# A 56x56 MetaFormer block on eight cores: a new order of work, PSUM banks from a table, and nine norm tiles centred on VectorE instead of TensorE

### What is the reference?

```python
x = x + _L0_conv_ref(_ln_c(x), L0_conv_W)          # channel norm; each image's channels scaled by a small circuit's output
t = _to_tokens(x)                                  # 3136 tokens of 64 channels per image
t = t + _L0_ffn_ref(_ln_t(t), gate_w, gate_b, W1, b1, W2, b2)
x = _from_tokens(t, x)
x = x + _L1_conv_ref(_ln_c(x), w1, b1, ..., w4, b4)  # four 1x5 / 5x1 convolutions with signs as weights
t = _to_tokens(x)
t = t + _L1_ffn_ref(_ln_t(t), mask, wr, br, w1, b1, w2, b2)
x = _from_tokens(t, x)

# _L0_ffn_ref: top 2 of 8 experts by softmax; all experts computed, weighted by cw
def step(acc, params):
    w1, bb1, w2, bb2, we = params
    h = jax.nn.gelu(xf @ w1 + bb1, approximate=False)      # 64 -> 128
    y = h @ w2 + bb2                                       # 128 -> 64
    return (acc + we[:, None] * y, None)

# _L1_ffn_ref: the 1567 tokens of an image with the largest routing weight go through a 64 -> 256 -> 64 MLP
weights = (jnp.einsum('bsd,do->bso', x, wr) + br)[..., 0]
_, idx = jax.lax.top_k(weights, k)
```

### Which lines change?

Three things change together. (1) `TIMETABLE`, and with it the order of every engine's queue: `tc`, `up`, `down` and the rest stand at other places, `fdown` is two stages (one for each hidden half) that can have other stages between them, and there are 23 filler matmuls (`idle`) in place of 33. (2) Each stage's PSUM bank is read from a table (`HOMES`); a stage that uses one half of a two-bank pair waits for the users of the other half through `PARTNER`. (3) For the nine of the 28 norm tiles that are named by `DVE_CENTRED`, `tc` is four plain transposes, and a new stage `centre` on VectorE sums the 64 channels of each token and subtracts the mean, in PSUM. (`centre` and its code are in the kernel before; its list was empty.) Besides, the routing weights are laid as 4 segments of 784 pixels, so that no row of the search is padding.

```diff
-SEGS, SLOTS = 4, 2
+SEGS = 4
+SEG = PIX // SEGS
+PARTS = (slice(0, T), slice(T, SEG))
...
+    "centre": {
+        (2, 5): 55.56, (2, 6): 62.12, (3, 0): 92.36, (3, 1): 100.76, (3, 2): 119.47, (3, 3): 129.42, (3, 4): 135.9,
+        (4, 0): 146.59, (4, 1): 157.99,
+    },
...
     "down": {
...
-        (4, 7): 130.66, (5, 0): 131.57, (5, 1): 132.47,
-        (5, 2): 133.37, (5, 3): 134.27, (5, 4): 138.65, (5, 5): 143.46, (5, 6): 144.36, (5, 7): 145.26, (6, 0): 153.98,
...
+        (4, 2): 107.45,
+        (4, 3): 108.25, (4, 4): 110.96, (4, 5): 111.76, (4, 6): 113.61, (4, 7): 115.46, (5, 0): 116.27, (5, 1): 121.33,
...
     "up": {
...
-        (4, 3): 110.63, (4, 4): 111.58, (4, 5): 113.06, (4, 6): 117.44, (4, 7): 121.78, (5, 0): 122.73, (5, 1): 126.39,
...
+        (4, 3): 102.99, (4, 4): 103.85, (4, 5): 106.5, (4, 6): 109.15, (4, 7): 110.01, (5, 0): 112.66, (5, 1): 114.51,
...
     "fdown": {
-        (0,): 214.63, (1,): 170.04, (2,): 206.15, (3,): 203.04, (4,): 196.93, (5,): 193.82, (6,): 210.21,
+        (0, 0): 161.52, (0, 1): 176.53, (1, 0): 182.88, (1, 1): 184.73, (2, 0): 173.2, (2, 1): 175.05, (3, 0): 195.7,
+        (3, 1): 198.05, (4, 0): 203.44, (4, 1): 204.38, (5, 0): 191.99, (5, 1): 200.4, (6, 0): 187.08, (6, 1): 189.43,
     },
...
-DVE_CENTRED = []
+DVE_CENTRED = [(2, 5), (2, 6), (3, 0), (3, 1), (3, 2), (3, 3), (3, 4), (4, 0), (4, 1)]
...
+HOMES = {
...
+    "down": {
+        "O0": [(0, 0), (0, 2), (0, 4), (0, 5), (0, 7), (1, 1), (1, 3), (1, 5), (1, 7), (2, 1), (2, 3), (2, 5),
...
             def turn(*stage):
 
-                b = BANK[stage]
-                need(pe, s_free[b], TURN[stage])
-                if stage[0] == "up" and TURN[stage] == first_up[b]:
-                    pe.wait_ge(s_free[b + "b"], sum(BANK[s] == b + "b" for s in BANK))
+                need(pe, s_free[BANK[stage]], TURN[stage])
+                if stage in PARTNER:
+                    other, uses = PARTNER[stage]
+                    need(pe, s_free[other], uses)
...
                 elif name == "fdown":
-                    k, = piece
-                    turn(*stage)
-                    for h in range(F_HALVES):
-                        done(pe, "fup", k, h)
-                        for i in range(2):
-                            last = pe.matmul(flat(*stage)[C * i:C * i + C, 0:T], FW2[:, h, :], G[:, HIDDEN["fgelu", k, h] % G_RING, i, :],
-                                             start=h == 0, stop=h == F_HALVES - 1)
-                    last.then_inc(s_full[BANK[stage]], 1)
+                    k, h = piece
+                    if h == 0:
+                        turn(*stage)
+                    done(pe, "fup", k, h)
+                    for i in range(2):
+                        last = pe.matmul(flat(*stage)[C * i:C * i + C, 0:T], FW2[:, h, :], G[:, HIDDEN["fgelu", k, h] % G_RING, i, :],
+                                         start=h == 0, stop=h == F_HALVES - 1)
+                    if h == F_HALVES - 1:
+                        last.then_inc(s_full[BANK[stage]], 1)
```

More of the change, by code:

```diff
@@ L33 @@
 CO = C // 4
-SEGS, SLOTS = 4, 2
-assert SEGS * SLOTS >= CHUNKS
+SEGS = 4
+SEG = PIX // SEGS
+PARTS = (slice(0, T), slice(T, SEG))
+assert SEG % TL == 0
 TRIES = P // SEGS // IMG
@@ L120 @@
     "acc": {
[8 rows of a table removed]
[8 rows of a table added]
     },
     "back": {
[4 rows of a table removed]
[4 rows of a table added]
     },
     "border": {
-        (): 217.7,
+        (): 201.2,
     },
     "cast": {
[4 rows of a table removed]
[4 rows of a table added]
+    },
+    "centre": {
+        (2, 5): 55.56, (2, 6): 62.12, (3, 0): 92.36, (3, 1): 100.76, (3, 2): 119.47, (3, 3): 129.42, (3, 4): 135.9,
+        (4, 0): 146.59, (4, 1): 157.99,
     },
     "circ_pow": {
-        (): 21.56,
+        (): 20.9,
     },
     "circ_s": {
-        (): 22.21,
+        (): 21.55,
     },
     "circ_sum": {
-        (): 19.27,
+        (): 18.61,
@@ L153 @@
     },
     "circ_vec": {
-        (): 20.68,
+        (): 20.02,
     },
     "circ_vec_read": {
-        (): 21.11,
+        (): 20.45,
     },
     "circ_z": {
-        (): 19.72,
+        (): 19.06,
     },
     "circ_z_read": {
-        (): 20.07,
+        (): 19.41,
     },
     "columns": {
-        (0,): 213.32, (1,): 200.04,
+        (0,): 180.83, (1,): 190.83,
     },
     "columns_read": {
-        (0,): 214.43, (1,): 202.1,
+        (0,): 182.05, (1,): 192.74,
     },
     "conv": {
-        (0,): 115.97, (1,): 137.18, (2,): 168.57, (3,): 164.56, (4,): 171.7, (5,): 178.35, (6,): 176.88,
+        (0,): 132.11, (1,): 149.56, (2,): 152.94, (3,): 151.58, (4,): 155.48, (5,): 163.51, (6,): 167.44,
@@ L174 @@
     },
     "conv_read": {
-        (0,): 117.59, (1,): 138.8, (2,): 170.19, (3,): 166.18, (4,): 173.32, (5,): 179.97, (6,): 178.5,
+        (0,): 133.62, (1,): 151.34, (2,): 155.28, (3,): 154.07, (4,): 156.99, (5,): 165.3, (6,): 168.95,
     },
     "cw_read": {
-        (0,): 41.56, (1,): 50.94, (2,): 86.72,
+        (0,): 40.52, (1,): 51.56, (2,): 83.38,
     },
     "cw_rows": {
-        (0,): 38.74, (1,): 49.86, (2,): 86.07,
+        (0,): 39.87, (1,): 50.46, (2,): 82.25,
     },
     "decide": {
-        (0,): 196.98, (1,): 200.09, (2,): 203.09, (3,): 206.2, (4,): 209.31, (5,): 212.42, (6,): 214.78, (7,): 217.04,
+        (0,): 182.84, (1,): 186.08, (2,): 188.43, (3,): 190.78, (4,): 193.34, (5,): 195.66, (6,): 198.01, (7,): 200.36,
@@ L207 @@
+        (3, 1): 198.05, (4, 0): 203.44, (4, 1): 204.38, (5, 0): 191.99, (5, 1): 200.4, (6, 0): 187.08, (6, 1): 189.43,
     },
     "ffn": {
[L209 removed]
+        (0,): 177.48, (1,): 185.71, (2,): 176.03, (3,): 199.0, (4,): 206.96, (5,): 201.35, (6,): 190.38,
     },
     "fgelu": {
[L212 removed]
@@ L213 @@
-        (3, 1): 199.37, (4, 0): 188.69, (4, 1): 193.02, (5, 0): 192.07, (5, 1): 190.59, (6, 0): 205.8, (6, 1): 208.91,
+        (0, 0): 159.91, (0, 1): 175.11, (1, 0): 180.98, (1, 1): 182.44, (2, 0): 170.46, (2, 1): 172.82, (3, 0): 191.85,
+        (3, 1): 195.32, (4, 0): 201.9, (4, 1): 202.82, (5, 0): 190.93, (5, 1): 194.4, (6, 0): 179.33, (6, 1): 184.79,
     },
     "fup": {
-        (0, 0): 209.26, (0, 1): 212.37, (1, 0): 163.61, (1, 1): 166.56, (2, 0): 201.59, (2, 1): 198.59, (3, 0): 200.64,
@@ L217 @@
-        (3, 1): 195.48, (4, 0): 187.59, (4, 1): 191.92, (5, 0): 190.97, (5, 1): 189.49, (6, 0): 204.7, (6, 1): 207.81,
+        (0, 0): 158.9, (0, 1): 174.1, (1, 0): 179.97, (1, 1): 181.43, (2, 0): 169.45, (2, 1): 171.81, (3, 0): 188.48,
+        (3, 1): 194.25, (4, 0): 198.95, (4, 1): 196.6, (5, 0): 186.13, (5, 1): 193.39, (6, 0): 178.32, (6, 1): 183.78,
     },
     "gate": {
-        (0,): 37.82, (1,): 48.71, (2,): 84.79,
+        (0,): 39.17, (1,): 47.7, (2,): 79.39,
     },
     "gate_both": {
-        (0,): 34.73, (1,): 45.81, (2,): 81.26,
+        (0,): 37.81, (1,): 45.37, (2,): 75.9,
@@ L224 @@
     },
     "gate_centre": {
-        (): 12.98,
+        (): 11.32,
     },
     "gate_centre_read": {
-        (): 13.63,
+        (): 12.26,
     },
     "gate_exp": {
-        (0,): 31.68, (1,): 39.81, (2,): 76.41,
+        (0,): 29.73, (1,): 41.46, (2,): 72.88,
     },
     "gate_first": {
-        (0,): 32.24, (1,): 40.3, (2,): 76.29,
+        (0,): 33.92, (1,): 42.02, (2,): 70.93,
     },
     "gate_max": {
-        (0,): 30.93, (1,): 38.53, (2,): 74.65,
+        (0,): 28.98, (1,): 40.25, (2,): 69.29,
@@ L239 @@
     },
     "gate_scale": {
-        (0,): 30.45, (1,): 30.69, (2,): 33.18, (3,): 38.29, (4,): 74.37, (5,): 73.29, (6,): 73.53,
+        (0,): 28.7, (1,): 33.07, (2,): 38.93, (3,): 37.57, (4,): 52.19, (5,): 61.16, (6,): 69.01,
     },
     "gate_second": {
-        (0,): 33.42, (1,): 44.05, (2,): 78.46,
+        (0,): 36.87, (1,): 43.61, (2,): 74.26,
     },
     "gate_sum": {
-        (0,): 36.04, (1,): 47.57, (2,): 84.06,
+        (0,): 38.55, (1,): 46.57, (2,): 78.1,
     },
     "gelu": {
[8 rows of a table removed]
[8 rows of a table added]
     },
@@ L259 @@
     "gelu_table": {
-        (0,): 33.83, (1,): 42.01, (2,): 80.55,
+        (0,): 31.94, (1,): 43.72, (2,): 76.58,
     },
     "glog": {
-        (0,): 26.39, (1,): 34.16,
+        (0,): 24.99, (1,): 31.73,
     },
     "glog_read": {
-        (0,): 29.27, (1,): 72.11,
+        (0,): 27.58, (1,): 35.78,
     },
     "glog_rows": {
-        (0,): 27.51, (1,): 35.33,
+        (0,): 26.11, (1,): 33.44,
     },
     "glog_turn": {
-        (0,): 28.42, (1,): 71.04,
+        (0,): 26.83, (1,): 34.1,
@@ L273 @@
     },
     "guess": {
-        (1, 1): 8.33, (1, 3): 12.92, (1, 5): 13.88, (2, 0): 27.0, (2, 1): 29.07,
+        (1, 1): 7.78, (1, 3): 11.06, (1, 5): 14.08, (2, 0): 26.61, (2, 1): 28.95,
     },
     "idle": {
[5 rows of a table removed]
[3 rows of a table added]
     },
     "low": {
-        (3, 0): 105.65, (3, 1): 114.36, (3, 2): 120.58, (3, 3): 150.28, (3, 4): 157.11, (3, 5): 167.86, (3, 6): 175.0,
+        (3, 0): 104.74, (3, 1): 125.72, (3, 2): 141.59, (3, 3): 145.3, (3, 4): 149.45, (3, 5): 152.78, (3, 6): 161.98,
     },
```

(219 more changed lines are left out.)

4 lines of the change are left out of this document (1 added, 3 removed), and 146 rows, old and new, of the table TIMETABLE.

### What does the profiler show before the change?

The page is one execution under the profiler, slowest core; times in us unless marked ns, Lnnn a source line. Parts: engine busy times, 40 slices in busy tenths (PEclk is TensorE's granted clock), DMA queues, the critical chain, the costliest instruction groups (busy, mean ns, idle before and its releaser), DMA issues.

```text
span 233.6 us, 3838 instructions; the slowest of 8 cores (231.7 to 233.6 us)
## 1 busy us (share of the span) xinstructions
PE 210.3 (90%) x1272; PEld 98.4 (42%) x1272; DVE 146.0 (62%) x352; ACT 128.1 (55%) x187; POOL 117.0 (50%) x95
## 2 busy tenths in 40 slices
PE   6976889999999788899999999999999899999780
PEld 3853633335323223343344344343447533544370
DVE  2794989864555995336567454547558514757675
ACT  2572588855626962557646535568434464754160
POOL 6550022166887176564848796748725961000042
PEclk9999999889999999999999999999999999999976
DMA  6930000365894001899923630000000000000025
GB/s 155 284 114 4 0 0 1 86 158 119 171 255 98 0 0 34 190 220 237 231 59 79 159 81 0 0 3 1 0 3 3 0 0 0 0 3 0 1 76 203
DMA packets 10548, 17.67 MB, mean 76 GB/s; under 512 B 1200, under 2 KB 10272, under 8 KB 10528
## 3 DMA queue, kind: packets, MB, share of 16 engines
q1 hardware_dynamic: 10384, 17.29, 30.3%
q10 hardware_dynamic: 144, 0.13, 0.2%
HBM read 15.61 MB, written 1.81 MB: 75 GB/s over the span
## 4 chain that ended last, share of the span: by engine, by line
PE 62%; DVE 16%; issue 5%; DMA 5%; POOL 5%; ACT 4%; SPq 0%; DVEq 0%; ACTq 0%; POOLq 0%
PE up L955 22%; PE bank_O L964 17%; PE bank_T L878 5%; PE bank_O L1034 5%; PE bank_N L886 4%; PE bank_O L981 3%; POOL rstd L702 3%; DMA weight_bcast<-cw_scratch 2%; DVE norm_tok L1132 2%; DVE var_sum L1114 2%; DVE x L1165 2%; DMA const_early<-early 2%; PE bank_N L1009 1%; POOL x L711 1%; ACT L732 1%
## 5 line engine op out<-in xcount | busy, mean ns | idle before, releaser
L711 POOL TENSOR_TENSOR x<-x,weighted 128x448 f32<-128x448 f32 x56 | 63.7, 1138 | 36.1 <-DVE weighted L1236 31.9
L822 ACT ACTIVATE gelu<-up,w_first 128x896 f32<-128x896 f32 x56 | 54.6, 1003 | 40.0 <-PE up L955 23.8
L702 POOL TENSOR_TENSOR rstd<-var_sum,minus_half 112x8 f32<-112x8 f32 x23 | 37.6, 1641 | 37.2 <-DVE var_sum L1114 37.0
L955 PE MATMUL up<-norm,w_first 64*128 64x448 f32 x224 | 54.0, 584 | 2.4 <-ACT gelu L822 1.8
L964 PE MATMUL bank_O<-gelu,w_more 128*64 128x448 f32 x224 | 50.6, 555 | 2.3 <-DVE weighted L1236 0.9
L1236 DVE SCALAR_TENSOR_TENSOR weighted<-bank_O,w_first,weight_bcast 128x448 f32<-128x448 f32 x56 | 37.7, 682 | 23.0 <-PE bank_O L964 19.6
L1114 DVE TENSOR_REDUCE var_sum<-square 112x8 f32<-112x520 f32 x28 | 19.2, 693 | 20.1 <-ACT square L746 19.8
L955 PEld LDWEIGHTS up<-norm,w_first 64*128 64x128 f32 x224 | 18.8, 188 | 26.4 <-issue 24.1
L964 PEld LDWEIGHTS bank_O<-gelu,w_more 128*64 128x64 f32 x224 | 12.8, 135 | 32.6 <-issue 32.1
L722 POOL TENSOR_TENSOR x<-x,x_in 128x448 f32<-128x448 f32 x3 | 4.0, 1344 | 33.1 <-DVE x_in L1322 33.1
L878 PE MATMUL bank_T<-const_early,x 128*112 128x128 f32 x120 | 16.8, 283 | 1.8 <-DVE x L1165 1.1
(11 more groups left out here) (168 smaller groups left out, 230.6 us busy)
## 6 DMA issues: line engine op xcount, KB each, us to landing
weight_bcast<-cw_scratch SPq DMA_DIRECT2D x54, 224.0 KB, 6.4
x_in<-x SPq DMA_DIRECT2D x7, 224.0 KB, 5.8
out<-x SPq DMA_DIRECT2D x7, 224.0 KB, 2.2
w_more<-more SPq DMA_DIRECT2D x1, 626.5 KB, 10.0
w_first<-weights SPq DMA_DIRECT2D x1, 596.0 KB, 9.0
const_late<-late SPq DMA_DIRECT2D x1, 228.5 KB, 7.4
const_early<-early ACTq DMA_DIRECT2D x1, 128.0 KB, 4.1
cw_scratch<-cw_rows SPq DMA_DIRECT2D x1, 112.0 KB, 2.2
```

The costliest lines, as they stand in the source:

```text
L702: pool.tensor_tensor(RS[:, layer - 1, k, :], VS[:, layer - 1, k, :], HALF_NEG[0:TL, :], ALU.pow).then_inc(s_rs, 1)
L711: pool.tensor_tensor(chunk(X2, k), chunk(X2 if e else X1, k), TMP[:, slot(TMP_RING, "mulw", k, e), :], ALU.add).then_inc(s_acc, 1)
L822: act.activation(G[:, n % G_RING, :, :], Z[BANK[stage]][:, :, 0:T], func, bias=bias[:, e:e + 1]).then_inc(s_free[BANK[stage]], 1)
L955: last = pe.matmul(Z[BANK[stage]][:, i, 0:T], w[h, e, :], src[h, k * T:(k + 1) * T], start=True, stop=True)
```

### How long did it take before?

| | before |
|---|---|
| time, median of 3 runs (lowest to highest) | 235.96 us (235.41 to 236.63) |
| profiled execution, own time | 235.36 us |
| span in its profile, slowest core | 233.6 us |
| spans of the eight cores | 231.7 to 233.6 us |
| TensorE matmul busy | 210.3 us (90%) |
| VectorE busy | 146.0 us (62%) |
| ScalarE busy | 128.1 us (55%) |
| GpSimd busy | 117.0 us (50%) |
| TensorE's share of the chain that ended last | 62% |

### Faster or slower?

Faster: a run takes 5.6% less time than it did.

The kernel after takes 222.73 us (median of 4 runs, 222.38 to 222.97) against 235.78 us for the kernel before (median of 4, 235.41 to 236.63): 13.05 us less, a ratio of 0.944 with a 95% interval from 0.9411 to 0.947. The profiled execution of the kernel after took 222.97 us, its longest span is 220.9 us, and in both profiles core 4 is the slowest.

What follows compares the result with a forecast made beforehand. The prediction took TensorE to bound the stages where the change acts. Its terms summed to 13 to 14 us saved, perhaps 1 us more from fewer fillers; it forecast 222 us, from 215 to 230, with faster at 0.89.

Steps and rivals of the forecast that it cites:

- Nine tiles as transposes: Norm tiles' `tc` on TensorE: four transposes at 0.53 us replace a 1.06 us centring, saving about 4.8 us, all on the path.
- VectorE's passes cost nothing: Centring on VectorE: about 1.4 us a tile, 12.6 us in all, against some 48 idle us in the two stretches.
- strongest counter-case: VectorE's in-order queue: centrings ahead of a `mulw` TensorE waits for put 12.6 us onto the path, about 241 us; slower 0.07.
- Like neighbours: `up` and `down` on TensorE: each neighbour of its own kind saves about 0.2 us; about ten more useful, about 2 us.
- Standstill before 100 us: Expert work moved ahead into TensorE's 4.5 us of standstill before 100 us may recover 2 to 3 us.
- Cut `fdown` and MLP work moved out of the search: Search: rounds pass after about 0.8 us instead of 1.65, some MLP moves into norm 4's wait; about 4 us over eight rounds.
- Perhaps 1 us from fewer fillers: Filler matmuls: having fewer of them gives perhaps 1 us more, beyond the sum of 13 to 14 us.

### Why was the prediction right, and which of its terms were not?

The forecast of 222 us (215 to 230, faster) stood against 222.73 us measured. The cause it named, less work and less standstill on a TensorE that is full, is the measured one: TensorE's busy time fell from 210.3 to 202.3 us and the span by 12.7. That its sum of 13 to 14 us came so close is partly luck. Three of its terms were too large, and gains that it did not count made up for part of that. On the slowest core these were 0.7 us by a clock that had fallen before and no longer fell, and 0.5 us by a turn of the gate's logits that moved ahead of the experts. Its terms, one by one:

- *Nine tiles as transposes, 4.8 us: the sign right, the size too large.* A tile's `tc` fell from 1.06 to 0.58 us, but with the centring matmul put back in the new order and VectorE's part kept, the kernel took 226.16 us: the transposes are worth 3.4 us. One of the nine tiles lies behind the experts, among stages that also wait for other engines, and in the experts some of what the transposes save comes back as waits (1.4 us with the matmul, 1.8 with the transposes, medians of the cores).
- *VectorE's passes cost nothing, 48 us being idle: right, but not for the reason given.* Without them and with TensorE centring, the new order took 225.63 us, with them 226.16. In the old order the same passes cost 6.6 us (242.65 against 236.06), though VectorE had the same idle time. By the traces, what decides is where they stand in VectorE's queue. In the new order, around the tile looked at, TensorE does two `up`, a `back` and two more `up` behind the transposes, and VectorE has read both `down` banks before it centres. In the old order a `down` follows the tile at once, VectorE reads the `down` banks only after centring, and the next `down` waits 1.29 us. The prediction's strongest counter-case (241 us, the passes ahead of the readings that TensorE waits for) is thus real: with the tiles centred on VectorE in the old order the kernel took 239.48 us, slower than without the change. The order is what excluded it, and the prediction did not look at the order there.
- *Like neighbours, 2 us: somewhat large.* The term was that a stage behind one of its own kind takes less time on TensorE. The `down` became 1.5 us shorter in sum, the `up` not at all by pairing. The old queue had 18 pairs of `up` already (20 after), but 8 runs of three to six `down`, which advance at about 0.9 us each, as their two banks have to be read; after, 23 pairs of `down` and no longer run. That a neighbour matters is shown: taking eight pairs of `up` apart, and with them `down` pairs, cost 2.0 us. The Trainium skill's page TensorEngine Tiling (Array Packing), Key Properties, says that changing the tiling mode drains TensorE. The trace agrees: `up` fills 64 rows by 128 columns and `down` 128 by 64, and two `up` in a row take 1.70 us and one alone 0.95, two `down` 1.65 and one alone 0.90.
- *Standstill before 100 us, 2 to 3 us: about right, and too large on the slowest core.* Over the eight cores TensorE stood still for 4.1 us from 46 to 100 us before and 1.5 after (medians). On the slowest core, waits from first to last `down` fell from 4.35 to 3.07 us, and the first `down` came 0.7 us earlier; there a `down` waited 1.66 us in the kernel after, as VectorE stood for 5.0 us waiting for a transfer of the gate's weights.
- *Cut `fdown` and MLP work moved out of the search, 4 us: the step that failed in size.* The search became 2.2 us shorter, not 4. The stage of the last conv and norm 4 became 1.9 us longer, by a conv (1.5 us) and a norm tile (0.43 us as transposes) that stood among the experts before; the experts are shorter by the same work, so this is no loss. MLP work that moved there took in part the place of fillers (8 became 1 in that stage). The named mechanism is in the trace: a round takes 2.52 us with half an `fdown` and 3.28 with a whole one. About half of the 2.2 us is from the cut itself: with each `fdown` in one piece again the search took 22.85 us on the three cores that kept their clock, against 21.77. What the prediction did not name is that the small piece is also a filler in each round: with `fdown` whole some rounds left TensorE waiting 0.55 to 0.96 us, and on five cores, the slowest among them, the clock fell. The kernel took 228.39 us, 5.7 more.
- *Perhaps 1 us from fewer fillers: 1.4 us came, at the end, and not by fewer fillers alone.* The stage of mask and output went from 15.88 to 14.45 us on the slowest core. There the grant was 0.57 before and 1.00 after, in the stretch in which the mask is spread; ahead of it the kernel after has a whole `fdown` of 1.65 us, where the kernel before has fillers and gaps. The five cores that kept their clock there before took 15.3 to 15.6 us already, and the median of the eight went from 15.6 to 14.8. This is read from the two traces; no run tried it by itself, and the cause stays open.

The measured outcome has one main cause: the new order of the engines' queues, TensorE's above all, with the banks that it needs. With it and no centring on VectorE at all, the kernel took 225.63 us, which is 10.1 of the 13.05 us. The centring is worth about 3 us on top of this order, and a loss of 3.8 us without it. Within the 10.1 us, the order, the bank table, the fillers and the new layout of the routing weights were not told apart, but for two pieces: taking pairs apart cost 2.0 us and whole `fdown`s 5.7, most of that by the clock.

### What carries over to other kernels?

Idle time of an engine says little about what a new stage on it costs: look at what stands behind the stage in its in-order queue, and who waits for that. Work moved from the bottleneck engine to an idle one paid here only together with an order that puts it where the bottleneck does something else; try the move in the old order and in the new, since its sign can differ. On a full TensorE count stages by kind and neighbour, and keep a small piece of other work for each round of a chain that waits for VectorE.

### What did the runs show of the hardware?

The clock fell after short waits, and not on every core. With each `fdown` in one piece, waits of 0.68, 0.55 and 0.96 us, all within 12 us, stood ahead of the fall on the slowest core. It fell from 2.4 to 1.2 GHz (mean grant 0.82 from 185 to 213 us); two `up` took 2.80 us instead of 1.70, most of it at the lower level. Another core had the same waits and kept its clock (1.00). The loss was about 4 us in one stage on the slowest core and 1.6 us on three others; the waits together were 2.2 us.

With the nine tiles centred on VectorE in the old order, two runs had about 12 us of waits from first to last `down`. Where the nine tiles went through TensorE as transposes, four of the eight cores had a mean grant of 0.97 from 100 to 168 us, and their clock fell at about 111 us, around a wait of 1.29 us close behind a transposed tile. Where they went as matmuls, all eight cores had 1.00 from 100 to 173 us, with the same wait of 1.29 us at the same tile. The Trainium skill's page TensorE: Matmul & The Clock Gate, Part 4, says that a matmul in transpose mode doesn't count as busy for the clock in the way others do. This pair of runs agrees, with one profiled execution of each. The kernel after keeps 1.00 on all eight cores from 46 to 154 us, with eight of the same transposes in an order with fewer waits. So from 50 us to the last `down` the clock fell only in the run that had both the transposes and the long waits; that it needs both is not shown.
